# Routing of a mixture-of-experts layer: picks taken from logit differences, both picks' rows in one pass

**Trace summary.** One profiled execution on the slowest core, in us unless ns is written; L12 is line 12 of the kernel. 1 busy time (PEld: TensorE's weight loads), 2 busy tenths in 40 slices (PEclk: granted clock), 3 DMA queues, 4 the chain that ended last, 5 costly groups with the idle time before them and its releaser, 6 DMA issues. The chain is left out here.

```text
span 737.5 us, 21262 instructions
## 1 busy us (share of the span) xinstructions
PE 566.0 (77%) x7870; PEld 451.3 (61%) x7870; DVE 493.5 (67%) x1345; ACT 436.8 (59%) x814; POOL 360.7 (49%) x564
## 2 busy tenths in 40 slices
PE   2579767877857779887798888857788877788980
PEld 1256545655544557766677666646687877677980
DVE  4388999999997877778777679996632424231163
ACT  1244665555534459997699789956666763444320
POOL 8133435345327734543576356728852574540360
PEclk9997999799987789999899999997999999999995
DMA  4455434645543456454555746434358898898730
GB/s 101 133 175 158 135 108 148 174 150 164 172 125 94 126 162 205 133 162 133 153 175 153 219 151 195 145 97 143 126 164 255 266 292 287 270 282 257 237 105 28
DMA packets 142837, 124.65 MB, mean 169 GB/s; under 512 B 12752, under 2 KB 125152, under 8 KB 142736
## 3 DMA queue, kind: packets, MB, share of 16 engines
q1 hardware_dynamic: 135024, 113.06, 50.5%
q0 software_dynamic: 4176, 8.53, 4.1%
q10 hardware_dynamic: 3536, 1.70, 0.8%
HBM read 86.81 MB, written 38.54 MB: 170 GB/s over the span
## 5 line engine op out<-in xcount | busy, mean ns | idle before, releaser
L1212 DVE TENSOR_REDUCE row_max<-bank 128x16 bf16<-128x1024 f32 x64 | 78.1, 1221 | 32.3 <-PE bank L1627 31.2
L1767 PE MATMUL bank<-w_in,w_hl 128*128 128x128 f32 x704 | 98.8, 284 | 0.0
L1004 ACT ACTIVATE probT<-bank 128x1024 f32<-128x1024 f32 x64 | 65.6, 1024 | 51.2 <-PE bank L1652 50.2
L887 POOL TENSOR_TENSOR prob_lo<-probT,prob_hi 128x384 f16<-128x384 f32 x64 | 66.8, 1044 | 46.9 <-ACT prob_hi L1007 46.5
L1767 PEld LDWEIGHTS bank<-w_in,w_hl 128*128 128x128 f32 x704 | 86.5, 194 | 0.2
L873 POOL TENSOR_TENSOR veps<-mv,eps 128x1 f32<-128x1 f32 x64 | 16.0, 251 | 136.8 <-DVE mv L1250 136.8
L1056 ACT ACTIVATE w_hl<-bank 128x512 f32<-128x512 f32 x88 | 52.6, 598 | 43.5 <-PE bank L1753 42.9
L896 POOL DMA_INDIRECT xs<-x_hl,pos x60 | 63.6, 1060 | 22.8 <-issue 17.2
L1753 PE MATMUL bank<-xT,w_in 128*128 128x128 f16 x1056 | 74.2, 220 | 0.0
L912 POOL DMA_INDIRECT w_hl<-ys,pos x52 | 51.7, 994 | 41.0 <-DMA ys<-w_hl 26.8
L1677 PE MATMUL bank<-consts,o_n 128*128 128x64 f32 x256 | 44.6, 300 | 30.4 <-DVE o_n L1231 26.8
(11 more groups left out here) (182 smaller groups left out, 1536.6 us busy)
## 6 DMA issues: line engine op xcount, KB each, us to landing
w_in<-w_scr SPq DMA_DIRECT2D x96, 512.0 KB, 4.6
q_scr<-q_hl SPq DMA_DIRECT2D x64, 128.0 KB, 2.7
k_scr<-k_hl SPq DMA_DIRECT2D x64, 128.0 KB, 2.3
q_st<-q_scr SPq DMA_DIRECT2D x32, 256.0 KB, 3.1
k_all<-k_scr SPq DMA_DIRECT2D x128, 64.0 KB, 2.5
xs_tile<-xs SPq DMA_DIRECT2D x42, 128.0 KB
ys<-w_hl SPq DMA_DIRECT2D x42, 128.0 KB
xs<-xs_tile SPq DMA_DIRECT2D x19, 256.0 KB, 3.3
```

The costliest lines, as they stand in the source:

```text
L887: pool.tensor_tensor(p_lo[u.buf][:, h, :], probT[u.buf][:, h, :], p_hi[u.buf][:, h, :], ALU.subtract).then_inc(lo_second[u.kind], 1)
L1004: act.activation(probT[u.buf][:, :, :].rearrange("p h q -> p (h q)"), bank[:, KEYS:KEYS + 2, :].rearrange("p a n -> p (a n)"), ACT.Exp, sc ...
L1212: dve.reduce_max(row_max[u.buf][:, :], bank[:, SC:SC + 2, :].rearrange("p a (h k) -> p (a h) k", k=S), AX.X).then_inc(max_done[a], 1)
L1767: last = pe.matmul(expert_y(x), hid[x.par][:, c, :], w2_t[x.wb][:, c, :], start=False, stop=c == FC - 1, skip_group_check=True)
```

**Old kernel.**

| what | value |
|---|---|
| time, median of three | 741.23 us (740.14 to 742.75) |
| profiled execution's own time | 739.34 us |
| its span | 737.5 us |
| TensorE busy | 566.0 us (77%) |
| VectorE busy | 493.5 us (67%), 1345 instructions |
| ScalarE busy | 436.8 us (59%), 814 instructions |
| GpSimd busy | 360.7 us (49%) |
| TensorE granted clock | 0.924 |

**Computes.**

```python
router_weights = softmax(xf @ rw + rb, axis=-1)      # 4096 tokens x 8 experts
topw, topi = top_k(router_weights, 2)                # ties: the lower expert first
topw = softmax(topw, axis=-1)
combine = zeros((T, E)).at[arange(T)[:, None], topi].add(topw)
h = gelu(einsum('td,edf->etf', xf, w1) + b1)         # exact gelu
eo = einsum('etf,efd->etd', h, w2) + b2
out = einsum('etd,te->td', eo, combine)
x = layernorm(x + out)
```

**Modification.** The picks are taken from the logits less their maximum, before any exponential. A candidate is an entry equal to zero; one instruction compares with zero and multiplies with the expert's number (8 for the first, 1 for the last), the largest of these is the pick. The first pick is masked with -1e30, the rest is shifted by its own maximum (kept in `m2`), and the same two steps give the second. All this follows the subtraction in slot g. ScalarE takes a second small exponential, of the second largest, in slot g+1. The difference of the two probabilities comes from one fused instruction. In the positions, the count is read from PSUM directly, scaling by 128 is fused with the addition to the ranks, and both picks' rows are computed by one product and one sum over [P, 2, n, E]. The numbers of steps that the semaphore counts with go from 31 to 24 per chunk, and TensorE may reuse the ranks' bank after 18 of them where it was 23.

```diff
-ROUTE_STEPS, RANKS_READ = 31, 23
+ROUTE_STEPS, RANKS_READ = 24, 18
...
                 if (c := routed_at(g, 1)) is not None:
                     act.wait_ge(less_ready, 2 * c + 1)
-                    act.activation(tmp[c][:, :, :], lg[c][:, :, :], ACT.Exp).then_inc(exp_of_less, 1)
+                    act.activation(tmp[c][:, :, :], lg[c][:, :, :], ACT.Exp)
+                    act.wait_ge(picks_ready, c + 1)
+                    act.activation(m1[c][:, :], m2[c][:, :], ACT.Exp).then_inc(exp_of_less, 1)
...
+            def flat(v):
+                return v.rearrange("p t e -> p (t e)")
+
+            def first_of(step, c, k):
+
+                step(dve.reduce_max(t1[c][:, :], prob[c][:, :, :], AX.X))
+                ins = dve.tensor_tensor(picks[c][:, k, :, :], prob[c][:, :, :], wide(t1, c), ALU.is_equal)
+                step(ins)
+
+            def numbered(c):
+                return rev_idx.unsqueeze(1).to_broadcast([P, NT[c], E])
+
             def route_logits(c):
...
                 dve.tensor_tensor(lg[c][:, :, :], lg[c][:, :, :], wide(t1, c), ALU.subtract).then_inc(less_ready, 1)
-
-            def first_of(step, c, m):
-
-                step(dve.reduce_max(m[c][:, :], prob[c][:, :, :], AX.X))
-                step(dve.tensor_tensor(tmp[c][:, :, :], prob[c][:, :, :], wide(m, c), ALU.is_equal))
-                step(dve.tensor_tensor(tmp[c][:, :, :], tmp[c][:, :, :],
-                                       rev_idx.unsqueeze(1).to_broadcast([P, NT[c], E]), ALU.mult))
-                step(dve.reduce_max(t1[c][:, :], tmp[c][:, :, :], AX.X))
+                dve.wait_ge(less_ready, 2 * c + 1)
+                step(dve.scalar_tensor_tensor(prob[c][:, :, :], lg[c][:, :, :], 0.0, numbered(c), ALU.is_equal, ALU.mult))
+                first_of(step, c, 0)
+                step(dve.scalar_tensor_tensor(flat(prob[c][:, :, :]), flat(picks[c][:, 0, :, :]), MASKED, flat(lg[c][:, :, :]),
+                                              ALU.mult, ALU.add))
+                step(dve.reduce_max(m2[c][:, :], prob[c][:, :, :], AX.X))
+                step(dve.tensor_tensor(prob[c][:, :, :], prob[c][:, :, :], wide(m2, c), ALU.subtract))
+                step(dve.scalar_tensor_tensor(prob[c][:, :, :], prob[c][:, :, :], 0.0, numbered(c), ALU.is_equal, ALU.mult))
+                first_of(step, c, 1)
+                dve.tensor_tensor(oh12[c][:, :, :], picks[c][:, 0, :, :], picks[c][:, 1, :, :], ALU.add).then_inc(picks_ready, 1)
 
             def route_probs(c):
 
-                step = Steps(c, 1)
+                step = Steps(c, 10)
                 dve.wait_ge(exp_of_less, 2 * c + 1)
                 step(dve.reduce_sum(t1[c][:, :], tmp[c][:, :, :], AX.X))
                 step(dve.reciprocal(t1[c][:, :], t1[c][:, :]))
-                step(dve.tensor_tensor(prob[c][:, :, :], tmp[c][:, :, :], wide(t1, c), ALU.mult))
-                first_of(step, c, m1)
-                step(dve.tensor_tensor(oh1[c][:, :, :], tmp[c][:, :, :], wide(t1, c), ALU.is_equal))
-                step(dve.scalar_tensor_tensor(prob[c]..., oh1[c]..., -2.0, prob[c]..., ALU.mult, ALU.add))
-                first_of(step, c, m2)
-                step(dve.tensor_tensor(oh2[c][:, :, :], tmp[c][:, :, :], wide(t1, c), ALU.is_equal))
-                dve.tensor_tensor(oh12[c][:, :, :], oh1[c][:, :, :], oh2[c][:, :, :], ALU.add).then_inc(picks_ready, 1)
-                dve.tensor_tensor(m2[c][:, :], m2[c][:, :], m1[c][:, :], ALU.subtract).then_inc(less_ready, 1)
+                dve.scalar_tensor_tensor(m2[c][:, :], m1[c][:, :], -1.0, t1[c][:, :], ALU.add, ALU.mult).then_inc(less_ready, 1)
 
             def route_positions(c):
...
                 dve.wait_ge(rank_ready, c + 1)
-                step(dve.tensor_copy(count[c][:, :], bank[:, O_B, RANK_COL + n * E:RANK_COL + (n + 1) * E]))
-                step(dve.tensor_tensor(over[c][:, :, 0:n], count[c][:, :].unsqueeze(2).to_broadcast([P, E, n]),
+                step(dve.tensor_tensor(over[c][:, :, 0:n], count.unsqueeze(2).to_broadcast([P, E, n]),
                                        tile_from[:, 0:n].unsqueeze(1).to_broadcast([P, E, n]), ALU.is_gt))
...
-                step(dve.tensor_scalar(e_first[c][:, :], e_first[c][:, :], float(P), None, ALU.mult))
-                step(dve.tensor_tensor(prob[c][:, :, :], ranks, e_first[c][:, :].unsqueeze(1).to_broadcast([P, n, E]), ALU.add))
-                step(dve.tensor_tensor(tmp[c][:, :, :], prob[c][:, :, :], oh1[c][:, :, :], ALU.mult))
-                step(dve.reduce_sum(m1[c][:, :], tmp[c][:, :, :], AX.X))
-                step(dve.tensor_tensor(tmp[c][:, :, :], prob[c][:, :, :], oh2[c][:, :, :], ALU.mult))
-                step(dve.reduce_sum(cw2[c][:, :], tmp[c][:, :, :], AX.X))
-                dve.tensor_copy(pos[c][:, 0, :], m1[c][:, :])
-                dve.tensor_copy(pos[c][:, 1, :], cw2[c][:, :]).then_inc(pos_ready, 1)
+                step(dve.scalar_tensor_tensor(prob[c][:, :, :], e_first[c]...to_broadcast([P, n, E]), float(P), ranks,
+                                              ALU.mult, ALU.add))
+                step(dve.tensor_tensor(rank_of_pick[c]..., flat(prob[c][:, :, :]).unsqueeze(1).to_broadcast([P, 2, n * E]),
+                                       picks[c]..., ALU.mult))
+                step(dve.reduce_sum(row_of_pick[c]..., rank_of_pick[c]..., AX.X))
+                dve.tensor_copy(pos[c][:, :, :], row_of_pick[c][:, :, :]).then_inc(pos_ready, 1)
```

More of the change, by code:

```diff
@@ L466, in build @@
         x2_tile = [sb(f"x2_tile{p}", [P, P]) for p in range(2)]
-        lg, prob, tmp, oh1, oh2 = [[sb(f"{n}{c}", [P, NT[c], E]) for c in range(CHUNKS)] for n in ("lg", "prob", "tmp", "oh1", "oh2")]
+        lg, prob, tmp = [[sb(f"{n}{c}", [P, NT[c], E]) for c in range(CHUNKS)] for n in ("lg", "prob", "tmp")]
+        picks = [sb(f"picks{c}", [P, 2, NT[c], E]) for c in range(CHUNKS)]
+        rank_of_pick = [sb(f"rank_of_pick{c}", [P, 2, NT[c], E]) for c in range(DENSE)]
+        row_of_pick = [sb(f"row_of_pick{c}", [P, 2, NT[c]]) for c in range(DENSE)]
         oh12 = [sb(f"oh12_{c}", [P, NT[c], E], bf16) for c in range(CHUNKS)]
         t1, m1, m2, cw1, cw2 = [[sb(f"{n}{c}", [P, NT[c]]) for c in range(CHUNKS)] for n in ("t1", "m1", "m2", "cw1", "cw2")]
-        count, over, e_tiles, e_first, e_end = [[sb(f"{n}{c}", s) for c in range(DENSE)] for n, s in (
-            ("count", [P, E]), ("over", [P, E, NTMAX]), ("e_tiles", [P, E]), ("e_first", [P, E]), ("e_end", [P, E]))]
+        over, e_tiles, e_first, e_end = [[sb(f"{n}{c}", s) for c in range(DENSE)] for n, s in (
+            ("over", [P, E, NTMAX]), ("e_tiles", [P, E]), ("e_first", [P, E]), ("e_end", [P, E]))]
         before = [sb(f"before{c}", [P, E, E]) for c in range(DENSE)]
@@ L1302, in route_probs @@
                 step(dve.reciprocal(t1[c][:, :], t1[c][:, :]))
-                step(dve.tensor_tensor(prob[c][:, :, :], tmp[c][:, :, :], wide(t1, c), ALU.mult))
-                first_of(step, c, m1)
-                step(dve.tensor_tensor(oh1[c][:, :, :], tmp[c][:, :, :], wide(t1, c), ALU.is_equal))
-                step(dve.scalar_tensor_tensor(prob[c][:, :, :].rearrange("p t e -> p (t e)"),
-                                              oh1[c][:, :, :].rearrange("p t e -> p (t e)"), -2.0,
-                                              prob[c][:, :, :].rearrange("p t e -> p (t e)"), ALU.mult, ALU.add))
-                first_of(step, c, m2)
-                step(dve.tensor_tensor(oh2[c][:, :, :], tmp[c][:, :, :], wide(t1, c), ALU.is_equal))
-                dve.tensor_tensor(oh12[c][:, :, :], oh1[c][:, :, :], oh2[c][:, :, :], ALU.add).then_inc(picks_ready, 1)
-                dve.tensor_tensor(m2[c][:, :], m2[c][:, :], m1[c][:, :], ALU.subtract).then_inc(less_ready, 1)
+                dve.scalar_tensor_tensor(m2[c][:, :], m1[c][:, :], -1.0, t1[c][:, :], ALU.add, ALU.mult).then_inc(less_ready, 1)
             def route_positions(c):
-                step = Steps(c, 15)
+                step = Steps(c, 12)
                 n = NT[c]
                 ranks = bank[:, O_B, RANK_COL:RANK_COL + n * E].rearrange("p (t e) -> p t e", e=E)
+                count = bank[:, O_B, RANK_COL + n * E:RANK_COL + (n + 1) * E]
                 dve.wait_ge(rank_ready, c + 1)
-                step(dve.tensor_copy(count[c][:, :], bank[:, O_B, RANK_COL + n * E:RANK_COL + (n + 1) * E]))
-                step(dve.tensor_tensor(over[c][:, :, 0:n], count[c][:, :].unsqueeze(2).to_broadcast([P, E, n]),
+                step(dve.tensor_tensor(over[c][:, :, 0:n], count.unsqueeze(2).to_broadcast([P, E, n]),
                                        tile_from[:, 0:n].unsqueeze(1).to_broadcast([P, E, n]), ALU.is_gt))
@@ L1327, in route_positions @@
                 step(dve.tensor_tensor(e_end[c][:, :], e_first[c][:, :], e_tiles[c][:, :], ALU.add))
-                step(dve.tensor_scalar(e_first[c][:, :], e_first[c][:, :], float(P), None, ALU.mult))
```

(21 more changed lines are left out.)

**Forecast.** VectorE and TensorE were taken to limit attention in turns; about two thirds of 5.1 us passed on, less 0.3 us lost, was given as 3.2 us: 738.0 us, between 734.0 and 741.5.

**Effect.** The edit saved 1.1% of the run time.

The changed kernel takes 732.93 us (731.79 to 735.27, four runs); the kernel before took 741.42 us beside it. The ratio is 0.9889, with a 95% interval of 0.9858 to 0.992: about 8.2 us less, where 3.2 us had been predicted and 734.0 us was the lower end of the range. The gain is clear of noise, though it is little over 1%.

What follows compares the result with a forecast made beforehand.

Steps and rivals of the forecast that it cites:

- Attention was taken to be shared between TensorE and VectorE: Attention stage: VectorE and TensorE alternate as limit, so about two thirds of the 5.1 us saved on VectorE is passed on.
- The picks' ten steps: End of the slot before: ten instructions, about 2.35 us; three of about 0.5 us stay behind the exponential; 1.0 us less.
- A step was priced at 0.24 us: VectorE's routing in chunk 0: each step takes its turn behind the last one, some 0.24 us per step.
- the saving at 1.7 us for a chunk: VectorE routing: 1.0 us less for probabilities and picks, 0.7 us less for positions; 5.1 us over three chunks under attention.
- TensorE's waits for the picks: Attention: TensorE stood 6.0 us in two waits; mostly no gain of its own, since VectorE is busy meanwhile.
- Chunks 3 and 4: Their routing, where VectorE is busy 40.04 of 130 us and TensorE 104.89: nothing gained.
- ScalarE's additional exponential: Chunks 3 and 4: the additional small exponential costs some 0.2 us per chunk; 0.3 us lost in the sum.
- The way to a slower kernel: Next slot's maxima delayed 2.4 us in three chunks, shorter later bursts falling in VectorE slack: 744 us; slower given 0.10.

**Why the prediction was right in direction and too small in size.**

The gain of 8.2 us has two causes. They are read from routing windows: a window runs on VectorE from a chunk's subtraction of the largest logit to the third row maximum of attention behind it, and the three windows together shrank by 7.91 us. The fewer steps on VectorE give 4.5 us of that: with the picks left at their old place, behind the exponentials, but with the changed kernel's number of steps, the windows of chunks 0, 1 and 2 shrank by 1.39, 1.64 and 1.44 us. The new place of the picks gives another 3.4 us, and 2.64 us of them in chunk 1 alone. The prediction had passed on 3.4 us of saved steps and had given the place nothing.

*Attention was taken to be shared between TensorE and VectorE, so that a microsecond saved on VectorE would be passed on by two thirds.* This step failed. VectorE is busy 94 of 120 us there on average, but before the change it had no gap between a routing burst and the next row maximum, in any of the three chunks. With the new positions alone, 0.86 us shorter in a chunk of eight tiles, the windows shrank by 0.84, 0.86 and 0.87 us: one to one. (This kernel's time fell by more, 5.6 us with 3.9 to 7.5 us in the interval; where the surplus comes from is open.) With the picks early but the steps refilled to the old number, chunks 0 and 2 kept 0.14 us each. A share of busy time over 120 us says nothing of a burst of 4 us.

*The picks' ten steps, moved ahead of the exponentials, were charged at full length wherever they stand.* So the place itself was given no gain. This is the other step that failed, and the larger one. In chunk 1 of the kernel before, VectorE idled 2.10 us right behind the subtraction of the largest logit, 0.57 us for GpSimd's rstd and 1.53 us for TensorE's scores. The ten steps, 2.7 us, went into that gap, and the next row maximum came 0.44 us later. (Another 0.35 us of the place's 2.64 us is a shorter wait of VectorE for the exponentials: 1.04 us with the picks at their old place, 0.69 us in the changed kernel.) In chunk 0 the gap was 0.61 us, in chunk 2 none, and there the steps did cost nearly all or all of their length (1.92 and 2.58 us). When the picks were taken early in chunk 1 alone, its window shrank by 4.28 us, as in the changed kernel, and the other two by 1.39 us each. The place was still worth 0.34 and 0.46 us in chunks 0 and 2: chunk 0 has its small gap, and in chunk 2 three of the ten steps had taken 0.40 to 0.77 us at the old place and took 0.22 us at the new one.

*A step was priced at 0.24 us and the saving at 1.7 us for a chunk, 5.1 us for three.* This was near, in part because two errors offset. In chunk 0 the picks and probabilities took 3.86 us and then 2.60 and 0.52 us, 0.74 us less where 1.0 was said; the positions took 2.92 us and then 2.08 us, 0.84 us less where 0.7 was said. Fewer steps alone shortened the windows by 4.5 us, not 5.1. That the changed kernel's window of chunk 0 shrank by 1.73 us is luck: 0.34 us of it is the place. Had the 5.1 us been passed on whole, the forecast would have been 736.3 us; the filled gap of chunk 1 is most of the rest of the way to 733. The sum has a slip besides: two thirds of 5.1 us less 0.3 us is 3.1 us, not 3.2.

*TensorE's waits for the picks, 6.0 us, were said to be no gain of their own.* Right. In chunk 0 the wait was 3.8 us, it is gone, and the place was worth 0.34 us there. VectorE was working without a gap while TensorE waited; in the changed kernel TensorE waits for `max_diag` instead, 9.7 us where it was 4.2. In chunk 1, where the place was worth 2.64 us, TensorE's wait with the picks left at their old place was only 0.98 us.

*Chunks 3 and 4 were to give nothing, and ScalarE's additional exponential to cost 0.3 us.* The first holds as far as can be seen: from the last row maximum to the last gelu the two kernels differ by 0.25 us. The exponential takes 0.19 us for eight columns and no cost of it shows.

*The way to a slower kernel, a delay of 2.4 us of the maxima in each of three chunks.* The delay was there, 1.92, 0.44 and 2.58 us, full length in one chunk of three. It was repaid at the end of the next slot, where the burst shrank from 3.9 us to 0.5 us in chunk 0, from 4.2 us to 0.6 us in chunk 1 and from 4.5 us to 0.6 us in chunk 2. Of this only 0.69 us in chunk 2 ran into slack, as a wait for TensorE's scores.

The Trainium skill, page "VectorE: DVE Perf Modes", section "Rules for kernel authors", says of chained VectorE operations that their count is to be kept small and not the semaphores. On the count the trace agrees: steps over 128x64 start 0.26 us apart, and two products of 0.22 us each became one over twice the columns at 0.29 us. The same row advises against fusing for performance. Here fusing was one of the ways to a smaller count, and the measurement decides: a fused compare-and-multiply takes 0.23 us where a plain compare took 0.22. What the semaphores cost, no run here shows.

**What to carry to other kernels.**

Price a step moved on an in-order engine twice: what it takes away from where it stood, and at the new place its length less the idle time that the timeline shows right behind it, instance by instance. Do not discount a saving by the engine's mean busy share; ask whether the engine idles between the burst and the next instruction that others wait for, and whether it will once the burst is gone (0.69 us of chunk 2 was lost in that way). And when two traces are compared, measure from landmark to landmark, since drift ahead of the change (2.5 us here) hides part of the difference.

**What the runs showed of the hardware.**

TensorE's granted clock differs between executions of the same kernel: over its twelve runs, the kernel with early picks and idle steps had between 0.912 and 0.931. It differs within a trace as well. In the stretch from the third to the fifth row maximum behind chunk 1's subtraction it was 0.79 in the kernel before (355.85 to 372.40 us), 0.89 in the changed kernel, in that with few steps but the picks at their old place and in that with the new positions alone, 0.80 in that with early picks in chunk 1 alone, and 0.79 in that with idle steps. The stretch was 16.6 us long before, 15.8 us in the three kernels at 0.89, and 16.9 and 16.6 us in those at 0.80 and 0.79. No pattern by the edit is seen, but each kernel has one trace only, so it is not shown that the edit has no part in it. The routing windows, set by VectorE, repeated to within some hundredths between kernels with the same steps in the chunk.

VectorE steps of one form did not always take the same time. In chunk 2, at the picks' old place, steps over 128x64 took 0.46, 0.40 and 0.77 us while GpSimd ran over 128x256, where the same steps took 0.22 or 0.23 us in the changed kernel. That GpSimd's work is the cause is not shown.
